# Node stage of a two-layer graph kernel: the sum, the statistics and the even normalised rows move to PSUM, and the closing multiplication and addition change engines

## The edit

- The sum of L1111 is written back into `psK` in place and no longer into `v`; the relu-and-add reads it there and writes `v`. PE's next product into that bank waits for `c_v`, no longer for `c_t2`. DVE's wait for `c_y` moves from the sum to the relu-and-add.
- `cmv` becomes four columns of the bank psS, one buffer for all elements.
- y of even elements is written into the bank psM4 by ACT; y of odd elements keeps SBUF, with both of the old buffers.
- `y * g`: DVE multiplies the even elements (out of psM4), POOL the odd ones.
- The closing addition: POOL makes it for every element, in order (`c_o`); DVE's addition is gone.

Shortened diff (line numbers and waits that matter here are kept):

```diff
+        y_even = psM[4]
+        cmv = psS[:, 0:4].rearrange("p (r c) -> p r c", c=2)
...
             def store(g, s):
-                sp.wait_ge(c_oe, g + 1)
-                sp.wait_ge(c_oo, g + 1)
+                sp.wait_ge(c_o, 2 * g + 2)
...
 # POOL
-                    if ran(q - 4, NQ):
-                        after_o(pool, it, k - 6)
-                        pool.wait_ge(c_y, q - 3)
-                        pool.tensor_tensor(yg[:, k % 2], y[:, k % 2], g_bc..., ALU.mult).then_inc(c_yg, 1)
-                    if k % 2 == 0 and ran(q - 5, NQ):
+                    if ran(q - 5, NQ):
                         j = k - 5
-                        pool.wait_ge(c_yg, q - 4)
+                        after_yg(pool, it, j)
                         pool.wait_ge(c_xb, q - 4)
                         xs = xg[:, x_slot(j), half(j)]
-                        pool.tensor_tensor(xs, yg[:, j % 2], xs, ALU.add).then_inc(c_oo, 1)
+                        pool.tensor_tensor(xs, yg[:, j % 2], xs, ALU.add).then_inc(c_o, 1)
+                    if k % 2 == 1 and ran(q - 4, NQ):
+                        after(pool, c_o, q - 5)
+                        pool.wait_ge(c_y, q - 3)
+                        pool.tensor_tensor(yg[:, k % 2], y_odd[:, (k - 4) // 2 % 2], g_bc..., ALU.mult).then_inc(c_ygo, 1)
...
 # PE, ahead of the product into psK
-                        after(pe, c_t2, q - 1)
+                        after(pe, c_v, q - 1)
...
 # ACT
-                        act.activation(cstd[:, k % 2], cmv[:, k % 2, :, 1], ACT.Sqrt, bias=eps[:]).then_inc(c_std, 1)
+                        act.activation(cstd[:, k % 2], cmv[:, :, 1], ACT.Sqrt, bias=eps[:]).then_inc(c_std, 1)
...
-                        after(act, c_yg, q - 4)
+                        if k % 2 == 1:
+                            after_yg(act, it, k - 5)
+                            y = y_even[:]
+                        else:
+                            after_yg(act, it, k - 7)
+                            y = y_odd[:, (k - 3) // 2 % 2]
...
 # DVE
-                        after(dve, c_y, q - 4)
                         dve.wait_ge(c_m2, q)
-                        dve.tensor_tensor(v[:, j % 4], psK[j % 2][:], a2[:, j // 2 % AS, half(j)], ALU.add
+                        dve.tensor_tensor(psK[j % 2][:], psK[j % 2][:], a2[:, j // 2 % AS, half(j)], ALU.add
                                           ).then_inc(c_t2, 1)
...
                         dve.wait_ge(c_h0, q)
+                        after(dve, c_y, q - 4)
                         dve.wait_ge(c_t2, q)
-                        dve.scalar_tensor_tensor(out=v[:, j % 4], in0=v[:, j % 4], scalar=0.0, in1=h0[:, j % HD],
+                        dve.scalar_tensor_tensor(out=v[:, j % 4], in0=psK[j % 2][:], scalar=0.0, in1=h0[:, j % HD],
                                                  op0=ALU.max, op1=ALU.add).then_inc(c_v, 1)
+                    if k % 2 == 0 and ran(q - 4, NQ):
+                        after(dve, c_o, q - 5)
+                        dve.wait_ge(c_y, q - 3)
...
+                        dve.tensor_tensor(yg[:, k % 2], y_even[:], g_bc..., ALU.mult).then_inc(c_yge, 1)
...
-                    if k % 2 == 1 and ran(q - 5, NQ):
-                        i = k - 5
-                        dve.wait_ge(c_xb, q - 4)
-                        dve.wait_ge(c_yg, q - 4)
-                        xs = xg[:, x_slot(i), half(i)]
-                        dve.tensor_tensor(xs, yg[:, i % 2], xs, ALU.add).then_inc(c_oe, 1)
...
-                        dve.scalar_tensor_tensor(out=cnr[:, b, 1], in0=cmv[:, b, :, 0], scalar=-1.0, in1=cnr[:, b, 0],
+                        dve.scalar_tensor_tensor(out=cnr[:, b, 1], in0=cmv[:, :, 0], scalar=-1.0, in1=cnr[:, b, 0],
...
-                            last = dve.bn_aggr(cmv[:, j % 2, r], cst[:, r])
+                            last = dve.bn_aggr(cmv[:, r], cst[:, r])
```

More of the change, by code:

```diff
@@ L156, in rgcn_kernel @@
         a2 = carve(0, AS, 2 * W2)
-        h0, v, y, yg = carve(2 * AS, HD, W2), carve(2 * AS + HD, 4, W2), carve(2 * AS + HD + 4, 2, W2), \
+        h0, v, y_odd, yg = carve(2 * AS, HD, W2), carve(2 * AS + HD, 4, W2), carve(2 * AS + HD + 4, 2, W2), \
             carve(2 * AS + HD + 6, 2, W2)
         cst = sb("cst", [P, 2, 6])
-        cmv = sb("cmv", [P, 2, 2, 2])
         cstd = sb("cstd", [P, 2, 2])
@@ L228, in rgcn_kernel @@
         c_y = sem("c_y")
-        c_yg = sem("c_yg")
+        c_yge = sem("c_yge")
+        c_ygo = sem("c_ygo")
         c_xb = sem("c_xb")
-        c_oe = sem("c_oe")
-        c_oo = sem("c_oo")
+        c_o = sem("c_o")
         def after(eng, s, count):
@@ L261, in half, with after_yg @@
             return slice(k % 2 * W2, (k % 2 + 1) * W2)
-        def after_o(eng, it, k):
+        def after_yg(eng, it, k):
             if k % 2 == 0:
-                after(eng, c_oe, TA // 2 * it + k // 2 + 1)
+                after(eng, c_yge, TA // 2 * it + k // 2 + 1)
             else:
-                after(eng, c_oo, TA // 2 * it + (k + 1) // 2)
+                after(eng, c_ygo, TA // 2 * it + (k + 1) // 2)
         block = ctx.enter_context(nc.Block())
@@ L538, in nodes_c @@
                                            ).then_inc(c_xb, 1)
-                    if ran(q - 4, NQ):
-                        after_o(pool, it, k - 6)
-                        pool.wait_ge(c_y, q - 3)
-                        pool.tensor_tensor(yg[:, k % 2], y[:, k % 2],
-                                           g_bc[:, :, :].rearrange("p j d -> p (j d)"), ALU.mult).then_inc(c_yg, 1)
-                    if k % 2 == 0 and ran(q - 5, NQ):
+                    if ran(q - 5, NQ):
                         j = k - 5
-                        pool.wait_ge(c_yg, q - 4)
+                        after_yg(pool, it, j)
                         pool.wait_ge(c_xb, q - 4)
                         xs = xg[:, x_slot(j), half(j)]
-                        pool.tensor_tensor(xs, yg[:, j % 2], xs, ALU.add).then_inc(c_oo, 1)
+                        pool.tensor_tensor(xs, yg[:, j % 2], xs, ALU.add).then_inc(c_o, 1)
+                    if k % 2 == 1 and ran(q - 4, NQ):
+                        after(pool, c_o, q - 5)
+                        pool.wait_ge(c_y, q - 3)
+                        pool.tensor_tensor(yg[:, k % 2], y_odd[:, (k - 4) // 2 % 2],
+                                           g_bc[:, :, :].rearrange("p j d -> p (j d)"), ALU.mult).then_inc(c_ygo, 1)
             node_loop(pool, nodes_c)
@@ L853, in nodes_c @@
                         act.wait_ge(c_nmr, q - 2)
-                        after(act, c_yg, q - 4)
+                        if k % 2 == 1:
[4 more added lines that the diff above has]
+                            y = y_odd[:, (k - 3) // 2 % 2]
                         for j in range(2):
-                            last = act.activation(y[:, s, j * D:(j + 1) * D], v[:, (k - 3) % 4, j * D:(j + 1) * D],
+                            last = act.activation(y[:, j * D:(j + 1) * D], v[:, (k - 3) % 4, j * D:(j + 1) * D],
                                                   ACT.Identity, bias=cnr[:, s, 1, j:j + 1], scale=cnr[:, s, 0, j:j + 1])
@@ L1117, in nodes_c @@
                         dve.wait_ge(c_h0, q)
+                        after(dve, c_y, q - 4)
                         dve.wait_ge(c_t2, q)
-                        dve.scalar_tensor_tensor(out=v[:, j % 4], in0=v[:, j % 4], scalar=0.0, in1=h0[:, j % HD],
+                        dve.scalar_tensor_tensor(out=v[:, j % 4], in0=psK[j % 2][:], scalar=0.0, in1=h0[:, j % HD],
                                                  op0=ALU.max, op1=ALU.add).then_inc(c_v, 1)
+                    if k % 2 == 0 and ran(q - 4, NQ):
+                        after(dve, c_o, q - 5)
+                        dve.wait_ge(c_y, q - 3)
+                        if isinstance(q, int) and q == 4:
+                            dve.wait_ge(s_gb, 64)
+                        dve.tensor_tensor(yg[:, k % 2], y_even[:], g_bc[:, :, :].rearrange("p j d -> p (j d)"), ALU.mult
+                                          ).then_inc(c_yge, 1)
                     if ran(q - 2, NQ):
```

## The computation

```python
h0 = relu(layernorm(x))
h = relu(rgcn_layer(h0, basis1, comp1, loop_w1, bias1, ...))   # agg + bias + h0 @ loop_w1
h = relu(rgcn_layer(h, basis2, comp2, loop_w2, bias2, ...))    # agg + bias + h @ loop_w2
h = h + h0
mu = h.mean(-1, keepdims=True)
var = ((h - mu) ** 2).mean(-1, keepdims=True)
return x + (h - mu) * rsqrt(var + 1e-5) * g + b
```

## The kernel as it stood

| | |
|---|---|
| median of 3 runs | 2517.03 us (2516.32 to 2517.33) |
| profiled execution, its own time | 2515.62 us |
| its span, first to last instruction | 2513.5 us |
| mean granted TensorE clock | 0.989 |
| busy share of the span | PE 93%, DVE 81%, ACT 45%, POOL 50% |
| node stage, first sum of an element (L1111) to the last | 1634.9 to 2492.9 us |

### Profiler output for the unedited kernel

How to read it: one execution, slowest core, us unless ns; L and a number is a source line. 1 busy time by engine, 2 the same in 40 slices (tenths; PEclk the granted TensorE clock), 3 DMA queues, 4 the chain that set the end, 5 groups by cost and what they waited for, 6 DMA issues and landing times.

```text
span 2513.5 us, 50839 instructions
## 1 busy us (share of the span) xinstructions
PE 2347.6 (93%) x13720; PEld 2027.7 (81%) x13720; DVE 2045.1 (81%) x5816; ACT 1142.3 (45%) x2664; POOL 1265.3 (50%) x999
## 2 busy tenths in 40 slices
PE   5999989999999799999999999899988888988896
PEld 4888778888888688888888888798888888888885
DVE  4877768777777777777777777699999999999998
ACT  3333333333333222222222222377777777777775
POOL 3224554444444233333333333367777777777777
PEclk9999999999999899999999999999999999999998
DMA  9996776676433233333333343467666666666673
GB/s 348 403 403 165 218 190 210 216 245 214 99 84 74 69 84 88 90 88 84 83 84 85 84 136 83 121 205 240 234 234 234 234 234 234 234 240 233 234 248 115
DMA packets 178173, 452.67 MB, mean 180 GB/s; under 512 B 23850, under 2 KB 82762, under 8 KB 178054
## 3 DMA queue, kind: packets, MB, share of 16 engines
q1 hardware_dynamic: 134470, 396.21, 45.4%
q0 software_dynamic: 40864, 52.68, 11.8%
q10 hardware_dynamic: 2720, 2.62, 0.3%
HBM read 259.02 MB, written 192.42 MB: 180 GB/s over the span
## 4 chain that ended last, share of the span: by engine, by line
PE 58%; DVE 20%; issue 16%; POOL 3%; DMA 1%; DVEq 1%; ACT 0%; SPq 0%; POOLq 0%; ACTq 0%
PE psM L620 51%; DVE dst_row L1119 6%; DVE cst L1140 5%; DVE dst_row L1111 4%; PE psT L569 2%; PE psT L594 2%; DVE cmv L1151 2%; POOL agg L487 2%; PE psS L583 1%; PE psS L581 1%; DVE cnr L1134 1%; DVE loB L878 1%; DVE cnr L1125 1%; POOL cr L473 1%; DVE loA L878 1%
## 5 line engine op out<-in xcount | busy, mean ns | idle before, releaser
L981 DVE SCALAR_TENSOR_TENSOR xg<-psM,cw,xg 128x256 f32<-128x256 f32 x1568 | 684.3, 478 | 355.9 <-PE psM L620 353.1
L620 PE MATMUL psM<-basis_hi,hiA 128*128 128x512 f32 x1960 | 796.3, 406 | 22.9 <-DVE loA L878 22.9
L620 PE MATMUL psM<-basis_hi,loA 128*128 128x512 f32 x1960 | 778.8, 397 | 0.0
L620 PE MATMUL psM<-basis_lo,hiA 128*128 128x512 f32 x1960 | 775.9, 396 | 0.0
L487 POOL DMA_INDIRECT agg<-magg,sidx x156 | 248.4, 1592 | 717.4 <-ACT magg L767 478.2
L620 PEld LDWEIGHTS psM<-basis_hi,hiA 128*128 128x128 f32 x1960 | 370.7, 189 | 93.8 <-issue 27.5
L620 PEld LDWEIGHTS psM<-basis_hi,loA 128*128 128x128 f32 x1960 | 370.8, 189 | 89.2
L620 PEld LDWEIGHTS psM<-basis_lo,hiA 128*128 128x128 f32 x1960 | 372.6, 190 | 67.7
L542 POOL TENSOR_TENSOR dst_row<-dst_row,g_bc 128x512 f32<-128x512 f32 x196 | 251.0, 1281 | 222.8 <-ACT dst_row L856 220.0
L736 ACT ACTIVATE xg<-psM,cw 128x256 f32<-128x256 f32 x392 | 164.7, 471 | 370.4 <-DVE xg L1091 225.3
L689 PE MATMUL psM<-loop_hi,hiB 128*128 128x256 f32 x784 | 236.1, 301 | 73.4 <-issue 73.3
(11 more groups left out here) (99 smaller groups left out, 4313.5 us busy)
## 6 DMA issues: line engine op xcount, KB each, us to landing
xg<-in_x_dram SPq DMA_DIRECT2D x196, 512.0 KB, 5.1
agg<-agg_init SPq DMA_DIRECT2D x194, 512.0 KB
basis_raw<-agg SPq DMA_DIRECT2D x98, 512.0 KB, 6.5
dst_row<-agg SPq DMA_DIRECT2D x98, 512.0 KB, 3.5
out_dram<-xg SPq DMA_DIRECT2D x97, 512.0 KB, 4.2
pre_e<-xg SPq DMA_DIRECT2D x98, 128.0 KB, 4.0
xg<-pre_e SPq DMA_DIRECT2D x98, 128.0 KB, 2.9
dst_row<-in_dst_dram SPq DMA_DIRECT2D x10, 625.0 KB, 12.0
```

The lines of the kernel that those rows point to most:

```text
L620: last = pe.matmul(psM[b][:], h[:, k % 2, kh * P:(kh + 1) * P], w[:, kh, b * W2:(b + 1) * W2], start=(n == 0), stop=(n == 3 * KH - 1))
L981: dve.scalar_tensor_tensor(out=acc[:, s, j], in0=psM[b][:, j * D:(j + 1) * D], scalar=cw[:, s, n + 2:n + 3], in1=acc[:, s, j], op0=ALU.mul ...
```

## Timing with the edit

New time over old: 0.961, so faster.

The changed kernel takes 2420.76 us (median of 4 runs, 2418.03 to 2421.08), the kernel before 2517.18 us in the same comparison: a ratio of 0.961 (95% interval 0.960 to 0.963), 96 us less. The forecast was 2413 us, 104 less. The profiled execution took 2421.01 us, its span 2418.9.

What follows compares the result with a forecast made beforehand. DVE was taken to bound the kernel, waiting 1.27 of its 8.61 us a pair for POOL. Terms of -83.7, -13.9, -5.1 and -1.0 took 2515.6 to 2411.9 us, plus 1.4 for the median: 2413 us, range 2400 to 2452.

Steps and rivals of the forecast that it cites:

- nine trips: Node stage's hardware-loop trips of 16 iterations: each falls from 71.6 to 62.3 us, together -83.7 us.
- 32 iterations behind them: Jump-free last stretch of the node stage: 16 pairs fall from 8.61 to PE's 7.74 us, -13.9 us.
- 12 iterations ahead of them: Six pairs before the loop trips, 8.59 us each: 0.85 us less a pair, -5.1 us.
- The holds are POOL's, and PSUM takes them away: DVE's relu-and-add and small product, reading two SBUF operands, wait for POOL; one PSUM operand saves 1.27 us a pair.
- A pair of 7.45 on DVE: DVE's two iterations, odd and even: 8.61 - 1.27 - 0.48 + 0.59 = 7.45 us.
- rival of dearer PSUM operands: Five DVE passes a pair pay a PSUM surcharge, 0.37 us: 7.82 a pair, 2442 us; chance 0.18.
- the sum in place: Rival: reading then writing one bank makes DVE's sum 1.31 us, its pair 8.76; slower, 2531 us; chance 0.04.
- PE's pace of 7.74: PE's iteration without a wait takes 3.87 us, 7.74 a pair, and decides where there are no jumps.
- each jump costs 2.73 us: DVE's hardware-loop jump, from (644.5 - 619.9) / 9, kept in the 62.3 us a trip after the change.
- That a trip would cost DVE's total, jump included, and not PE's plus the jump: A 16-iteration trip costs the larger total: PE 61.9, DVE 8 x 7.45 + 2.73 = 62.3 us.
- rival of mutual waits: PE and DVE wait for each other: 7.89 us a pair, the jump stays whole, 2449 us; chance 0.09.
- Multiplication and addition exchanged for nothing: On DVE the odd iteration's closing addition leaves (-0.48 us), the even rows' multiplication comes in (+0.59 us a pair).

Runs made afterwards that it cites:

- experiment 1: Changed kernel with the sum back in `v` and the statistics back in SBUF: 2694.0 us, ratio 1.070 to the kernel before.
- experiment 2: Changed kernel with the sum alone back in SBUF: 2503.8 us (one run).
- experiment 3: Changed kernel with the statistics (`cmv`) alone back in SBUF: 2542.2 us (one run).
- experiment 4: Kernel before with every POOL pass of the node stage cut to one of 512 columns, DVE's program unchanged: 2409.9 us (one run).
- experiment 5: Kernel before with only the sum and the statistics moved to PSUM; y, multiplication and closing additions stay: 2382.5 us, ratio 0.947.
- experiment 7: Changed kernel moving 8 instead of 128 partitions in the node stage's loads and stores after the first eight groups: 2418.1 us (one run).
- experiment 10: Kernel before with the sum and the statistics in PSUM, plus one DVE semaphore increment ahead of its loop: 2414.7 us (one run).
- experiment 8: Changed kernel with 32 DVE semaphore increments ahead of the node stage, shifting its loop by 32 places: 2386.23 us, ratio 0.949.

## Looking back

### Why the prediction was right, and which terms were off

Its steps, each against the profiled executions (2515.6 to 2421.0 us, -94.6):

| term of the sum | forecast | measured |
|---|---|---|
| nine trips | -83.7 | 574.25 - 644.5 = -70.3 |
| 32 iterations behind them | -13.9 | 120.87 - 137.7 = -16.8 |
| 12 iterations ahead of them | -5.1 | 1698.03 - 1652.95 = 45.08, -6.5 |
| the end | -1.0 | 25.75 for 28.8, -3.0 |
| start of the stage, not forecast | 0 | 1652.95 for 1650.95, +2.0 |

- *The holds are POOL's, and PSUM takes them away*: shown, by the rows above and by experiments 1 to 4. Of the forecast's 1.27 us a pair, 2 x (852 - 680) + 2 x (604 - 159) ns = 1.23 disappeared.
- *A pair of 7.45 on DVE*: it is 7.50 (the nine trips' steady iterations are 3.45 and 4.05 us from sum to sum). The passes are 10 to 17 ns longer than the forecast took them (680 against 670 for the relu-and-add, 680 against 663 for the extra pass, 669 against 654 for the sum). That this is the price of PSUM is not shown: `loA`, whose operands are as before, went from 674 to 680 ns as well (rows below, before and after), and in experiment 4, with both operands in SBUF, the relu-and-add takes 683 and the small product 158 (159 with the change). A surcharge for PSUM of any size that matters is excluded, so the rival of dearer PSUM operands and that of the sum in place fall. The rule of the Trainium skill that the prediction weighed ("Perfetto Trace Analysis", section "Optimizing Scalar/DVE Operations") would make 0.33 us a pair, an estimate by that page; the pair is 0.05 above the forecast, and the measurement decides.

```profile
L878 DVE SCALAR_TENSOR_TENSOR loA<-psT,hiA 128x512 fp32r<-128x512 f32 x144 | 97.1, 674 | 0.0
L883 DVE SCALAR_TENSOR_TENSOR loA<-psT,hiA 128x512 fp32r<-128x512 f32 x144 | 97.9, 680 | 0.0
```

- *PE's pace of 7.74* was too slow by the 0.12 us of waiting an iteration that the prediction named as possible; it is 7.47. DVE's 7.50 is then the longer of the two, and the unrolled iterations gave 2.9 and 1.4 us more.
- **The step that missed: "each jump costs 2.73 us", kept for the trips after.** (574.25 - 72 x 7.50) / 9 = 3.8 us now, some 1.1 more, nine times: 9.7 us, and with 72 x 0.05 = 3.6 for the pair nearly all of the 13.4 that the trips fell short. The prediction took the jump for a fixed cost of the loop. It is a fetch of instructions that depends on where the loop lies: with the loop thirty-two places further on, nine trips take 541.05 us from sum to sum, (541.05 - 72 x 7.50) / 9 = 0.1 us a jump. That the forecast came within 8 us is in part luck: the rows of the table that came out better than forecast gave back 6 of these 13 us.
- *That a trip would cost DVE's total, jump included, and not PE's plus the jump* holds: 8 x 7.50 + 3.8 = 63.8 us, and DVE waits for nobody else. The rival of mutual waits, with 7.89 a pair, falls.
- *Multiplication and addition exchanged for nothing*: right as a cost (0.59 us in, 0.48 out). But experiment 5 shows that it was not needed either: the kernel without it is at 2382.5 us, and with both free of long jumps the two lie at 59.8 and 60.1 us for 16 iterations, since PE's 7.47 and DVE's 7.50 a pair are all but equal.

What differs between the jump before and the longer one with the change shows in the instruction queue. First the idle time of DVE before (2196.53 to 2199.01 us), then after (2136.80 to 2140.61):

```profile
q14 instruction: 1, 0.01, 1.2%
```

```profile
q14 instruction: 2, 0.02, 2.0%
```

At each jump two such packets follow one another. In the kernel before and in experiments 1 and 2 the first one starts 0.4 to 3.1 us before DVE runs dry, and DVE is idle for 2.5 to 2.8 us; in the changed kernel and in experiments 3, 4, 7 and 10 it starts 0.03 to 0.9 us after that, and DVE is idle for 3.1 to 3.8 us. What sets this head start stays open. The place of the loop alone does not: experiment 4 has the DVE program of the kernel before and 30.2 / 9 = 3.4 us a jump. Nor does the load on the DMA engines (experiment 7).

### What to carry to other kernels

Where GpSimd passes run beside VectorE, look for VectorE instructions of one form with two lengths: if the long ones read two SBUF operands and end with a GpSimd pass, keep one of the operands in PSUM before any work is moved between the two engines. Moving work changes which instructions meet, and can make the holds larger (experiment 1). When a hardware loop shows an idle time at each jump, count the packets of its instruction queue, and try other numbers of instructions ahead of the loop (here 32 helped and one hurt) or a shorter body before the work inside is touched.

### What the runs showed of the hardware that was not expected

The jump, above: some 0.1 us or less, or 2.5 to 3.8 us, by one place in the program. And PE's clock behind a long jump: busy time and granted clock (the third number from the end) in three stretches around the jump at 2136.8 us of the changed kernel,

```profile
2138.90:2142.00 3.10, 0.60 (x7) 0.40 (x5) 1.39 (x3) 1.26 (x3) 0.00 (x0) 1.00 0.01 3
2142.00:2144.10 2.10, 2.10 (x12) 2.10 (x13) 2.06 (x7) 0.00 (x0) 0.85 (x1) 0.65 0.88 187
2144.10:2146.90 2.80, 2.80 (x18) 2.80 (x17) 2.77 (x9) 2.07 (x5) 2.80 (x3) 0.65 0.94 376
```

After 2.5 us without work PE runs for some 5 us with a granted clock of 0.65, so a good part of them at 1.2 GHz and not 2.4. Not every jump does this. Of the nine jumps of the changed kernel, with PE idle for 2.1 to 2.7 us, six are followed by a clock of 0.50 to 0.65 over some 4 us and three by 1.00; of the nine of the kernel before, with 1.7 to 1.8 us idle, two are followed by 0.65 and 0.73 over some 3 us and seven by 1.00. The idle time alone does not tell them apart: 2.12 us came before a clock of 0.65, and 2.18 before 1.00. It costs the changed kernel nothing that shows: the first iteration behind a jump takes DVE 4.08 or 4.09 us from sum to sum at either clock, as in experiment 8, where PE has no such stop.
